# First expert in plain fp32, first norm in three groups, routing split: one change to the opening of an eight-core transformer kernel

### Which function is being tuned?

```python
xn = _layernorm(x, axis=-1)                 # x: (4, 1024, 128)
x = x + _L0_attn_ref(xn, ...) + _L0_ffn_ref(xn, W1, b1, W2, b2, Wr, br)
xn = _layernorm(x, axis=-1)
x = x + _L1_attn_ref(xn, ...) + _L1_ffn_ref(xn, ...)

def _layernorm(x, axis=-1, eps=1e-05):
    m = jnp.mean(x, axis=axis, keepdims=True)
    v = jnp.var(x, axis=axis, keepdims=True)
    return (x - m) / jnp.sqrt(v + eps)

def _L0_ffn_ref(x, W1, b1, W2, b2, Wr, br):          # 8 experts, top 2
    logits = xf @ Wr + br
    topk_val, topk_idx = jax.lax.top_k(logits, K)
    scores = jax.nn.softmax(topk_val, axis=-1)
    h = jnp.einsum('nd,edh->enh', xf, W1) + b1[:, None, :]
    a, g = jnp.split(h, 2, axis=-1)
    act = jax.nn.silu(a) * g
    out_e = jnp.einsum('enh,ehd->end', act, W2) + b2[:, None, :]
    ...
```

### What does the change do?

The first expert's W1 products of pass one are made in plain fp32 from `xnT` and the weights as they come. Its high and low parts are made later, for pass two alone. The first norm has three groups (tiles 0 to 2, 3 and 4, 5 to 7); the root of the first is a square root on ScalarE, with a reciprocal on VectorE. The norm of each tile releases its own transpose. The low part of the second expert's W1 moves from VectorE to GpSimd. The two halves of the routing stand behind two activation products. Nine warm-up products become six.

```diff
-WARM = (8, 9, 2)
+WARM = (8, 6, 2)
-LN1 = (slice(0, 3), slice(3, NX))
+LN1 = (slice(0, 3), slice(3, NTL), slice(NTL, NX))
 # ScalarE
-            S.activation(warm[:, :], power[:, 0:1], ACT.Silu).then_inc(warm_done, 1)
+            S.activation(warm[:, 0:1], eps[:, :], ACT.Sqrt).then_inc(warm_done, 1)
...
-            high(0)
+            act.wait_ge(first_moments, 1)
+            S.activation(ln[:, 2, LN1[0]], moments[:, LN1[0], 1], ACT.Sqrt, bias=eps[:, :]).then_inc(first_root, 1)
+            S.activation(warm[:, 1:2], eps[:, :], ACT.Silu)
+            xT_out(0)
             xh_out(0)
+            high(1)
...
-                        if u == 0:
-                            high(1)
                         if u == 1:
-                            xT_out(0)
+                            xT_out(1)
                             xh_out(1)
-                            xT_out(1)
                             high(2)
...
-                    if c == 0 and 0 < e < E - 2:
-                        high(e + 2)
+                    if c == 0 and 0 < e < E - 1:
+                        high((e + 2) % E)
 # GpSimd
-            root(LN1[0], 1)
-            pool.wait_ge(xn_ready, 1)
-            low(0)
-            root(LN1[1], 2)
+            root(LN1[1], 1)
+            pool.wait_ge(ln_ready, 1)
+            low(1)
+            root(LN1[2], 2)
             low(2)
...
             low(7)
+            low(0)
 # VectorE
+            def first_inverse_sd():
+
+                var, r, s0, rstd = (ln[:, k, LN1[0]] for k in (1, 2, 3, 5))
+                V.tensor_scalar(var, moments[:, LN1[0], 1], EPS, None, ALU.add)
+                dve.wait_ge(first_root, 1)
+                link(V.reciprocal(r, r))
+                link(V.tensor_tensor(s0, r, r, ALU.mult))
+                link(V.scalar_tensor_tensor(out=s0, in0=s0, scalar=-0.5, in1=var, op0=ALU.mult, op1=ALU.mult))
+                link(V.scalar_tensor_tensor(out=rstd, in0=s0, scalar=1.5, in1=r, op0=ALU.add, op1=ALU.mult))
...
-            link(statistics(CHUNKS[0][1], NX))
+            link(statistics(*CHUNKS[1]))
             variance(LN1[1])
             x_low(0)
+            inverse_sd(LN1[1], 1)
+            dve.sem_inc(ln_ready, 1)
             normalise1(1)
...
                         if u == 0:
-                            dve.wait_ge(w1h_ready, 2)
-                            V.tensor_tensor(W1l[1], experts[:, 1, 0:2 * HF], W1h[1].bitcast(F32),
-                                            ALU.subtract).then_inc(w1l1_ready, 1)
+                            link(statistics(NTL, NX))
+                            variance(LN1[2])
                         if u == 1:
                             x_low(1)
                             running_sums()
+                        if u == 2:
+                            inverse_sd(LN1[2], 2)
+                            dve.sem_inc(ln_ready, 1)
                         if u == 3:
                             best_one()
+                        if u == 4:
                             second_best()
 # TensorE
+            def first_hidden():
+
+                pe.wait_ge(xT_ready, 1)
+                pe.wait_ge(first_in, 16)
+                for j in range(2):
+                    for half in range(2):
+                        last = mm(bank[2 * j + half][:, 0:width[0]], experts[:, 0, half * HF + j * P:half * HF + (j + 1) * P],
+                                  xnT[:, cols[0]])
+                    last.then_inc(h_ps, 1)
...
                 for e in range(E):
-                    hidden(c, e)
                     if c == 0 and e == 0:
+                        first_hidden()
                         transposes1(1)
+                    else:
+                        hidden(c, e)
```

More of the change, by code:

```diff
@@ L208, in build @@
         moments = sb("moments", [P, NX, 2])
-        power, warm = sb("power", [P, NX]), sb("warm", [P, 1])
+        power, warm, eps = sb("power", [P, NX]), sb("warm", [P, 2]), sb("eps", [P, 1])
         xst, gsum = sb("xst", [P, NX, D]), sb("gsum", [P, 3, D])
@@ L297, in build @@
         var_ready, root_ready = sem("var_ready"), sem("root_ready")
+        first_moments, first_root = sem("first_moments"), sem("first_root")
         ln_ready, xn_ready, xno_ready, gsum_ready = sem("ln_ready"), sem("xn_ready"), sem("xno_ready"), sem("gsum_ready")
@@ L309, in build @@
         r_ps, r_act, r_dve = sem("r_ps"), sem("r_act"), sem("r_dve")
-        w1h_ready, w1l_ready, w1l1_ready = sem("w1h_ready"), sem("w1l_ready"), sem("w1l1_ready")
+        w1h_ready, w1l_ready = sem("w1h_ready"), sem("w1l_ready")
         h_ps, sil_ready, h_used = sem("h_ps"), sem("sil_ready"), sem("h_used")
@@ L382, in _ @@
             sp.dma_start(experts[:, 0, 0:2 * HF], a["experts"][0][:, 0:2 * HF]).then_inc(first_in, 16)
-            sp.dma_start(x[:, LN1[1], :], a["x"][:, LN1[1], :]).then_inc(xo_in, 16)
+            sp.dma_start(x[:, 3:, :], a["x"][:, 3:, :]).then_inc(xo_in, 16)
             for e in range(E):
@@ L482, in xT_out @@
             def xT_out(c):
-                act.wait_ge(xl_ready, c + 1)
+                act.wait_ge(xT_ps, c + 1)
                 S.activation(xnT[:, cols[c]], bank[6 + c][:, 0:width[c]], ACT.Copy).then_inc(xT_ready, 1)
             def xh_out(c):
-                act.wait_ge(xT_ps, c + 1)
                 S.activation(xh[:, cols[c]], bank[6 + c][:, 0:width[c]], ACT.Copy).then_inc(xh_ready, 1)
@@ L702, in _ @@
             link = Chain(pool, g_chain)
+            link(G_.memset(eps[:, :], EPS))
             link(G_.memset(power[:, :], -0.5))
@@ L712, in low @@
             def low(e):
-                pool.wait_ge(w1h_ready, e + 1)
+                pool.wait_ge(w1h_ready, e or E)
                 G_.tensor_tensor(W1l[e], experts[:, e, 0:2 * HF], W1h[e].bitcast(F32),
                                  ALU.subtract).then_inc(w1l_ready, 1)
-            root(LN1[0], 1)
-            pool.wait_ge(xn_ready, 1)
-            low(0)
-            root(LN1[1], 2)
+            root(LN1[1], 1)
+            pool.wait_ge(ln_ready, 1)
+            low(1)
+            root(LN1[2], 2)
             low(2)
-            pool.wait_ge(xn_ready, 2)
+            pool.wait_ge(xn_ready, NTL)
             pool.wait_ge(xno_ready, ST - 1)
@@ L888, in statistics @@
                 return last
+            def first_inverse_sd():
[6 more added lines that the diff above has]
+                link(V.scalar_tensor_tensor(out=rstd, in0=s0, scalar=1.5, in1=r, op0=ALU.add, op1=ALU.mult))
             def normalise1(c):
-                inverse_sd(LN1[c], c + 1)
-                dve.sem_inc(ln_ready, 1)
                 for t in range(*CHUNKS[c]):
-                    last = normalise(xst, t)
-                last.then_inc(xn_ready, 1)
+                    normalise(xst, t).then_inc(xn_ready, 1)
             def x_low(c):
@@ L903, in _ @@
             link(statistics(*CHUNKS[0]))
-            variance(LN1[0])
+            for t in range(*CHUNKS[0]):
+                last = V.bn_aggr(moments[:, t, :], stats[:, t, :])
+            last.then_inc(first_moments, 1)
+            dve.wait_ge(first_moments, 1)
+            first_inverse_sd()
             normalise1(0)
             dve.wait_ge(xo_in, 16)
-            link(statistics(CHUNKS[0][1], NX))
+            link(statistics(*CHUNKS[1]))
             variance(LN1[1])
             x_low(0)
+            inverse_sd(LN1[1], 1)
+            dve.sem_inc(ln_ready, 1)
             normalise1(1)
@@ L1163, in transposes1 @@
             def transposes1(c):
-                pe.wait_ge(xn_ready, c + 1)
                 for t in range(*CHUNKS[c]):
+                    pe.wait_ge(xn_ready, t + 1)
                     last = pe.transpose(bank[6 + c][:, sub(c, t)], xst[:, t, :], ident)
@@ L1213, in others_sum @@
                 pe.transpose(bank[7][:, 3 * D:4 * D], gsum[:, 2, :], ident).then_inc(gT_ps, 1)
+            def first_hidden():
[6 more added lines that the diff above has]
+                    last.then_inc(h_ps, 1)
             def hidden(c, e):
                 n = width[c]
-                pe.wait_ge(w1h_ready, e + 1)
+                pe.wait_ge(w1h_ready, e or E)
+                pe.wait_ge(xh_ready, c + 1)
                 for j in range(2):
@@ L1225, in hidden @@
                         mm(o, W1h[e][:, hcols], xh[:, cols[c]], True, False)
-                    pe.wait_ge(*((w1l1_ready, 1) if e == 1 else (w1l_ready, e + 1 - (e > 1))))
+                    pe.wait_ge(w1l_ready, e or E)
                     for half in range(2):
@@ L1433, in _ @@
                 n, xc, zc = width[c], (xh[:, cols[c]], xl[:, cols[c]]), (zh[:, cols[c]], zl[:, cols[c]])
-                pe.wait_ge(xh_ready, c + 1)
                 for e in range(E):
-                    hidden(c, e)
                     if c == 0 and e == 0:
+                        first_hidden()
                         transposes1(1)
+                    else:
+                        hidden(c, e)
                     if c == 0 and e == 1:
```

### What does the profiler show before the change?

The page is one execution under the profiler, slowest core; times in us unless marked ns, Lnnn a source line. Parts: engine busy times, 40 slices in busy tenths (PEclk is TensorE's granted clock), DMA queues, the critical chain, the costliest instruction groups (busy, mean ns, idle before and its releaser), DMA issues.

```text
span 132.3 us, 2883 instructions; the slowest of 8 cores (129.9 to 132.3 us)
## 1 busy us (share of the span) xinstructions
PE 125.1 (95%) x1023; PEld 108.2 (82%) x1023; DVE 91.1 (69%) x241; ACT 86.2 (65%) x182; POOL 40.1 (30%) x71
## 2 busy tenths in 40 slices
PE   5987999999999999999999899999999998999982
PEld 4754999899999999999999767778877877787731
DVE  0486999898565668788766689959868786781122
ACT  4116695895432577772678895866887868689830
POOL 4233245458267878400005792000030000000000
PEclk9999999888889999999999999999999999999999
DMA  3899998000000009985670147686400000000002
GB/s 60 211 277 329 278 335 290 4 0 2 0 0 5 0 23 306 285 191 143 159 203 28 45 139 177 163 177 162 117 15 5 0 0 5 0 0 0 5 0 79
DMA packets 7247, 13.95 MB, mean 105 GB/s; under 512 B 1354, under 2 KB 3250, under 8 KB 7106
## 3 DMA queue, kind: packets, MB, share of 16 engines
q1 hardware_dynamic: 6930, 13.66, 37.6%
q10 hardware_dynamic: 304, 0.12, 0.5%
HBM read 7.35 MB, written 1.74 MB: 69 GB/s over the span
## 4 chain that ended last, share of the span: by engine, by line
PE 79%; DVE 8%; DMA 4%; issue 2%; POOL 1%; ACT 1%; SPq 1%; DVEq 0%; ACTq 0%
PE banks L1158 76%; DMA x_tok<-x_dram 4%; DVE mx L1093 2%; POOL ln L710 1%; DVE stats L887 1%; ACT experts L538 1%; DVE mx L1090 1%; PE banks L1393 1%; PE banks L1254 1%; PE banks L1386 1%; DVE moments L866 1%; DVE x_tok L990 0%; DVE xn L882 0%; DVE actT L1005 0%; DVE x_tok L1134 0%
## 5 line engine op out<-in xcount | busy, mean ns | idle before, releaser
L538 ACT ACTIVATE experts<-banks 128x512 f32<-128x512 f32 x48 | 27.1, 600 | 6.8 <-PE banks L1158 5.8
L1093 DVE TENSOR_REDUCE mx<-banks 128x2 f32<-128x768 f32 x28 | 25.8, 952 | 6.7 <-PE banks L1158 6.5
L617 ACT ACTIVATE sil<-banks,pack 128x384 f32<-128x384 f32 (+1 forms) x32 | 16.8, 528 | 19.6 <-PE banks L1158 19.5
L1158 PE MATMUL banks<-xh,W1s 128*128 128x384 f32 (+1 forms) x128 | 26.3, 328 | 0.3 <-DVE actT L1005 0.2
L1005 DVE SCALAR_TENSOR_TENSOR actT<-banks,pack,sil 128x384 f32<-128x384 f32 (+1 forms) x32 | 17.3, 548 | 7.2 <-ACT sil L617 6.8
L1158 PE MATMUL banks<-experts,actT 128*128 128x128 f32 x160 | 21.4, 283 | 0.0
L1158 PEld LDWEIGHTS banks<-xh,W1s 128*128 128x128 f32 x128 | 20.2, 196 | 1.2 <-ACT xh L488 0.5
L1158 PEld LDWEIGHTS banks<-experts,actT 128*128 128x128 f32 x160 | 20.3, 199 | 0.0
L1158 PE MATMUL banks<-xl,W1s 128*128 128x384 f32 (+1 forms) x64 | 15.0, 317 | 0.1
L990 DVE SCALAR_TENSOR_TENSOR x_tok<-banks,w,x_tok 128x128 f32<-128x128 f32 x40 | 11.8, 345 | 4.5 <-PE banks L1158 3.6
L714 POOL TENSOR_TENSOR W1s<-experts,W1s 128x512 fp32r<-128x512 f32 x7 | 9.1, 1303 | 13.3 <-ACT W1s L480 11.6
(11 more groups left out here) (217 smaller groups left out, 202.4 us busy)
## 6 DMA issues: line engine op xcount, KB each, us to landing
experts<-experts_dram SPq DMA_DIRECT2D x7, 384.0 KB, 11.3
qp<-qp SPq DMA_DIRECT2D x1, 1792.0 KB, 8.5
W1s<-kz SPq DMA_DIRECT2D x2, 624.0 KB
pack<-pack_dram SPq DMA_DIRECT2D x1, 1028.0 KB, 15.1
W1s<-kz SPq DMA_DIRECT2D x2, 432.0 KB
W1s<-k_held SPq DMA_DIRECT2D x4, 144.0 KB
pack<-pack_dram SPq DMA_DIRECT2D x1, 544.0 KB, 8.5
W1s<-kz SPq DMA_DIRECT2D x2, 192.0 KB
```

Source lines behind the costliest of these rows:

```text
L538: S.activation(pT[:, n % 8, :], bank[score_bank(n)[0]], ACT.Exp).then_inc(p_ready, 1)
L617: S.activation(sil[:, u % 2, 0:n], bank[2 * (u % 2)][:, 0:n], ACT.Silu, bias=b1[:, j, e:e + 1]).then_inc(sil_ready, 1)
L1093: V.tensor_reduce(best, scores.rearrange("p (k r n) -> p r k n", k=3, r=2), AX.XY, ALU.max).then_inc(a_used, 1)
L1158: return pe.matmul(o, l, r_, start=first, stop=last, **k)
```

### What were the times without the change?

| | |
|---|---|
| median of 3 runs | 133.18 us (132.99 to 133.22) |
| profiled execution, its own time | 134.08 us |
| span of the slowest core (of the others: from 129.9) | 132.3 us |
| PE busy (TensorE matmul) | 125.1 us, 95% |
| PEld busy (TensorE weight load) | 108.2 us, 82% |
| DVE busy (VectorE) | 91.1 us, 69% |
| ACT busy (ScalarE) | 86.2 us, 65% |
| POOL busy (GpSimd) | 40.1 us, 30% |
| share of the chain that ended last | PE 79%, DVE 8%, DMA 4%, POOL 1%, ACT 1% |

### What happened to the run time?

Change in run time: +1.8%.

The changed kernel takes 135.93 us (median of 4 runs, 135.15 to 136.84) against 133.20 us (132.99 to 133.36): the ratio is 1.0179 (95% interval 1.0131 to 1.0226), 2.7 us slower.

A forecast was written before the change was run, and what follows sets the result against it. Before TensorE's dense stretch from about 13.3 us, a chain through VectorE (first norm, second norm, first activation product) was taken to bound the kernel. Of 1.3 us, 0.5 to 0.6 stayed: 133.2 - 0.5 = 132.7 us, range 131.7 to 133.7.

The forecast's parts named there:

- TensorE "hardly waits" from 13.3 us on: TensorE from about 13.3 us: full, 95% of the span its own, so the change is worth what it brings forward that stretch.
- The first norm would bring the first product from 9.27 us to about 8.3, and plain fp32 would cost 2.6 us.: Opening: root about 0.25 us and reciprocal 0.16 replace GpSimd's 0.86 us power and 1.0 us wait; first expert ends near 10.9.
- The second half of the second expert would start near 13.9 us on TensorE against 14.6, and 0.5 to 0.6 us would be left.: Second expert: starts near 12 us; its second half waits for VectorE's second activation product, behind 1.15 us of statistics replacing 0.68.
- The low part on GpSimd and the split routing would cost nothing more.: After the second expert's start: GpSimd's low part and the split routing add nothing to TensorE's remaining gain of 0.5 to 0.6 us.
- The named other side, the low part that holds VectorE's norm.: GpSimd's second-expert low part delays VectorE's norm of tiles 3 and 4, TensorE about 1 us later: 133.7 us; slower overall 0.28.
- The later tables on GpSimd.: Smaller risk later: GpSimd's tables come some 3.7 us later, behind the first expert's low part; second norm's root had 1.65 us slack.

### Why was the prediction wrong?

Forecast was 132.7 us, a gain of 0.5 us; the changed kernel takes 135.93 us against 133.20.

**The main cause** is that the change made VectorE later where it sets the pace, from 12 to 24 us, and that TensorE had no slack behind it. VectorE's last step of the routing that ScalarE waits for, the difference of the two best experts' logits, comes at 23.58 us against 21.98 (medians of the cores), 1.60 us later. Of this, 0.91 us is VectorE's part of the inverse root of the new third norm group, which now stands between the third and the fourth activation product: from the third one to the routing it is 1.96 us against 1.05, on every core. Another 0.69 us is the routing's second half, moved behind one more activation product: 4.79 us from the routing's start to the difference against 4.10. The new opening made up for nothing, as the third activation product started when it did before (16.84 us against 16.82). ScalarE runs in order: it waits for the difference ahead of its tanh, and behind the tanh stand copies that TensorE needs. So TensorE waits 1.8 to 1.9 us on all eight cores where it waited at most 0.10 us before, and its second pass over the experts starts 1.58 us later. Behind that wait the clock fell on two cores, and the time is the slowest core's; this is about 1.3 us more.

With the routing in one piece, ScalarE's copy of the second expert's W1 back behind the first silu, and GpSimd's low part behind the norm of tiles 3 and 4, the kernel takes 133.11 us against 133.12 (ratio 1.0017, 0.9986 to 1.0047): these three put back, no loss is left that can be measured. The third group's root is still where it was in that kernel; the copy's place wins back 0.7 us ahead of it.

Point by point:

- *TensorE "hardly waits" from 13.3 us on, so that what is brought forward there is worth its length.* It hardly waited, but it had no slack: in both kernels, on every core, the transpose of the other half's sum starts 2.23 us behind VectorE's difference, and the second pass 22.14 to 22.18 us behind it wherever the clock held. The forecast read "no wait" as "no limit".
- *The first norm would bring the first product from 9.27 us to about 8.3, and plain fp32 would cost 2.6 us.* Right in its parts and too large in its sum. The root takes 0.30 us in place of 0.86 on GpSimd, and the reciprocal 0.18; the first product starts 4.02 us behind the first statistics in place of 5.02, but only on three cores. On the other five TensorE came to the transposes late, straight out of its warm-up products without idle time, and the median start is 8.53 us against 8.92: 0.4 us and not 1.0. The first expert takes 2.85 us in fp32.
- *The second half of the second expert would start near 13.9 us on TensorE against 14.6, and 0.5 to 0.6 us would be left.* It started at 14.24 us against 14.43 (medians), and at VectorE's third activation product nothing was left (16.84 us against 16.82). ScalarE's copy of the second expert's W1 waits for that expert's DMA (11.05 us on core 2), the first silu runs behind it, and VectorE stands idle for 0.65 us there and for 0 to 0.91 us on the others. The sum had no term for this wait. With the copy behind the first silu and the routing in one piece the third activation product starts at 16.30 us, with the low part moved too at 16.13: the lead was there to be had.
- *The low part on GpSimd and the split routing would cost nothing more.* This step failed most, and with it a term that the sum doesn't have. The split alone, in the kernel before, started the second pass 0.73 us later (though its time, 133.54 us, ratio 1.0033 with 0.9986 to 1.0079, can't be told from before). The rest of the change without the split started it 0.91 us later. The prediction counted the statistics of tiles 5 to 7 on VectorE, but not their root, the 0.91 us ahead of the routing.
- *The named other side, the low part that holds VectorE's norm.* The mechanism is real, and it was priced rightly at 1 us, but it hits single cores: one of eight in the changed kernel's profile, where the norm of two tiles took 1.59 us instead of 0.60, two of eight with the routing and the copy put back. As the slowest core is the metric, it was still the last piece: releasing the low part behind the norm took the kernel from 134.32 us (ratio 1.0074, 1.0035 to 1.0113) to 133.11 (ratio 1.0017, 0.9986 to 1.0047). The Trainium skill, "SBUF — State Buffer", section "SBUF: two separate sides", describes the ports that VectorE and GpSimd share as an exclusive lock held for a whole instruction; this trace agrees, the norm's 1.61 us being its own 0.60 and most of the low part's 1.26.
- *The later tables on GpSimd.* They came 5.6 us later, not 3.7 (the last rows of the keys' table start at 46.0 us against 40.4, median of the cores), and from the second pass's start to the first product that reads the queries or keys of the attention there are 34.4 us in both kernels. They cost nothing up to there.
- *What the forecast had no term for: the clock.* Behind TensorE's bare wait, two cores of the changed kernel had a mean granted clock of 0.50 to 0.68 in the two stretches from 26 to 30 us (most of that time at 1.2 GHz instead of 2.4), and lost 1.4 to 1.5 us against the other six; one of them is the slowest core, 133.9 us against at most 132.3 for those six. With six unused products in the wait no core's clock fell there, and the kernel took 134.65 us although the second pass was as late as ever (45.93 us). So about 1.3 us of the 2.7 us is the clock, by the times of the two kernels, whose intervals overlap. The Trainium skill, "TensorE: Matmul & The Clock Gate", section "What's actually happening", says that activity releases the throttle and that idling brings it back; the trace agrees with the direction.

### What carries over to other kernels?

An engine that shows no waits may have no slack either: before something on another engine is made later, look whether the interval from the producer to its use is the same on all cores (here 2.23 us), though the data reach the cores at different times. If it is, the producer sets the pace, and the 0.15 us between its end and its use are the hand-over. When one group of small operations becomes two, the second group is a new term of its own on the engine that runs it (here 0.91 us). When an operation is moved in the order of one in-order engine, follow it through every engine behind it: VectorE's difference, ScalarE's tanh, ScalarE's unrelated copies, TensorE. In a kernel measured by its slowest core, look at all the cores, as a collision on two of them, or a clock that falls on two of them, is in the time in full while the median core doesn't show it.

### What did the runs show of the hardware?

- A bare wait of TensorE of 1.9 us was followed by half the clock on two of eight cores (with ScalarE's copy behind the first silu on one of four), and one of 0.84 to 0.88 us (the split alone in the kernel before) on none. Six products on zeros in the long wait prevented it. Behind the collision of norm and low part the clock fell to 0.50 on two of the fourteen cores that had it, over all kernels.
- VectorE's norm of two 128x128 tiles takes 0.60 us alone and 1.55 to 1.67 us (on none to four of the eight cores of a kernel) when GpSimd's 128x512 subtraction (1.27 us) starts beside it. In the same way the 128-column scan took 1.31 us when such a subtraction was already running, and 0.48 us in the kernel before, where it started 0.12 us ahead of the subtraction; there the tiny product behind it took the 1.05 us.
- The table load of ScalarE between square root and silu took 1.28 us and was hidden behind VectorE's norm. The Trainium skill, "ScalarE: Activation LUTs", section "What ACT_TABLE_LOAD costs", has about 1283 ns for the load and about 1380 ns more for a drain; the trace agrees with the first, and no drain shows on either side of the load (0.01 us ahead of it, 0.02 us behind).
